# Eight-core six-block decoder: early value projection for the second half of heads, paced loads, router powers on GpSimd, and a new engine order

### Which function is being tuned?

```python
# block 3 (routed experts)
scores = jax.nn.softmax(logits.astype(jnp.float32), axis=-1)      # 8 experts
top_vals, idx = jax.lax.top_k(scores, K)
xs = xt[:, None, :] * weights[:, :, None]
...
for e in range(E):
    h = jax.nn.silu(jnp.einsum('tkd,hd->tkh', xs, w1[e]) + b1[e])
    x2 = jnp.einsum('tkh,dh->tkd', h, w2[e]) + b2[e]
    x3 = jnp.einsum('tkd,hd->tkh', xs, w3[e]) + b3[e]
    y = y + jnp.sum(x2 * x3 * mask[:, :, None], axis=1)
...
# block 4 (delta rule, 16 value heads of 64, 8 key heads)
mixed = hidden_states @ W_qkv.T                                     # then a causal conv of 4 taps
mixed = jax.nn.silu(y).transpose(0, 2, 1)
z = (hidden_states @ W_z.T).reshape(b, s, NVH, DV)
q, k, v = jnp.split(mixed, [KEY_DIM, 2 * KEY_DIM], axis=-1)
def step(Sst, inp):
    q_t, k_t, v_t, g_t, b_t = inp
    Sst = Sst * jnp.exp(g_t)[..., None, None]
    kv = jnp.einsum('bhkv,bhk->bhv', Sst, k_t)
    delta = (v_t - kv) * b_t[..., None]
    Sst = Sst + k_t[..., None] * delta[..., None, :]
    o = jnp.einsum('bhkv,bhk->bhv', Sst, q_t)
    return (Sst, o)
h_ = o * jax.nn.silu(z)
h_ = h_ * jax.lax.rsqrt(mean(h_ * h_) + EPS) * norm_weight
return h_ @ W_out.T
...
# block 6 (ternary experts): softmax over 8 experts, the top one is used
probs = jax.nn.softmax(h @ router_w.T, axis=-1)
```

### Which lines change?

In the delta block the second half of heads gets its own tile of values. Its projection (v_ps.1) goes to the lane's second bank after the lane's p.1, before the solves of half 0, where it had waited for the end of half 0 (keep_hT.0); high.0, which uses that bank next, waits for the SiLU. The loads are split into smaller named pieces with a semaphore each, and SyncE, after x and the constants, issues a piece only when the piece two before it has landed; the users wait for their own piece. In both routers the exponential is e raised to a power on GpSimd, and the sum is a step of VectorE. The window mask moves into a region that is reused later, and MERGE is a new string for all four engines.

```diff
@@ -38,15 +38,15 @@
         "gpsimd": "root prob rstd"},
     "routed": {
         "tensor": "xT_ps first_ps xsT_ps.0 xsT_ps.1 h_ps.0 x3_ps.0 h_ps.1 x3_ps.1 x2_ps.0 x2_ps.1 z_ps",
-        "scalar": "xT sh exp xsT.0 xsT.1 hT.0 hT.1",
-        "vector": "xn top sub sh rsum score best place sel0 sel x3.0 x3.1 prod.0 prod.1 y.0 y.1 y.2 z x_new stats.0 stats.1 stats.2",
-        "gpsimd": "xs.0 xs.1 rstd"},
+        "scalar": "xT sh xsT.0 xsT.1 hT.0 hT.1",
+        "vector": "xn top sub sh sum rsum score best place sel0 sel x3.0 x3.1 prod.0 prod.1 y.0 y.1 y.2 z x_new stats.0 stats.1 stats.2",
+        "gpsimd": "power xs.0 xs.1 rstd"},
     "delta": {
         "tensor": "xT_ps ba_ps v_ps.0 z_ps.0 gram.0 keys.0 gram.1 keys.1 "
-                  "low.0 high.0 first.0 second.0 solve0.0 carry.0 solve1.0 output.0 turn_h.0 out.0 v_ps.1 z_ps.1 "
+                  "v_ps.1 low.0 high.0 first.0 second.0 solve0.0 carry.0 solve1.0 output.0 turn_h.0 out.0 z_ps.1 "
                   "low.1 high.1 first.1 second.1 solve0.1 carry.1 solve1.1 output.1 turn_h.1 out.1",
-        "scalar": "xT ba silu_v.0 silu_z.0 decay.0 gather.0 decay.1 gather.1 keep_low.0 join_high.0 keep_q.0 join.0 keep_u0.0 keep_u1.0 square.0 keep_hT.0 "
-                  "silu_v.1 silu_z.1 keep_low.1 join_high.1 keep_q.1 join.1 keep_u0.1 keep_u1.1 square.1 keep_hT.1",
+        "scalar": "xT ba silu_v.0 silu_z.0 decay.0 gather.0 decay.1 gather.1 silu_v.1 keep_low.0 join_high.0 keep_q.0 join.0 keep_u0.0 keep_u1.0 square.0 keep_hT.0 "
+                  "silu_z.1 keep_low.1 join_high.1 keep_q.1 join.1 keep_u0.1 keep_u1.1 square.1 keep_hT.1",
         "vector": "xn n.0 p.0 n.1 p.1 again.0 sub.0 gate.0 squares.0 mean.0 add_x.0 again.1 sub.1 gate.1 squares.1 mean.1 add_x.1 stats.0 stats.1 stats.2",
         "gpsimd": "rows.0 beta.0 rows.1 beta.1 root.0 scale_h.0 root.1 scale_h.1 rstd"},
     "biased": {
...
@@ -146,14 +147,19 @@
         self.loads[name] = (sem, pairs)
         return sem, 16 * len(pairs)
 
-    def issue(self, queue, names):
+    def issue(self, queue, names, ahead=None):
+        begun = []
         for name in names.split():
             sem, pairs = self.loads[name]
+            if ahead and len(begun) >= ahead:
+                queue.wait_ge(*begun[-ahead])
             for dst, src in pairs:
                 queue.dma_start(dst, src).then_inc(sem, 16)
-
-
-LANE, EARLY = 22528, 14848
+            begun.append((sem, 16 * len(pairs)))
+
+
+
+LANE, EARLY, AHEAD = 22528, 14848, 2
 SEQUENCE = ("first", "window", "context", "routed", "delta", "biased", "quantised")
 
 
...
@@ -583,7 +589,8 @@
     parts = [T.early(f"routed_{n}", [3, E * 128], BF16) for n in ("b2_parts", "b3_parts")]
     weights = T.mem.load("routed_in", [
         (T.iota8[:, :], A["iota8"]), (gate[:, :], A["L0_ffn_gateT"]), (b1[:, :], A["L0_ffn_b1T"]),
-        *((w[:, :, :], A[f"L0_ffn_{n}"]) for w, n in ((w1, "w1T"), (w2, "w2T"), (w3, "w3T"), (sw1, "sw1T"), (sw2, "sw2T"), (sw3, "sw3T")))])
+        *((w[:, :, :], A[f"L0_ffn_{n}"]) for w, n in ((sw1, "sw1T"), (sw2, "sw2T"), (sw3, "sw3T")))])
+    w1_in, w2_in, w3_in = (T.mem.load(f"routed_{n}", [(w[:, :, :], A[f"L0_ffn_{n}T"])]) for w, n in ((w1, "w1"), (w2, "w2"), (w3, "w3")))
     of = lambda buf, h: buf[:, 4 * h:4 * h + 4, :]
     T.bias_parts = parts
 
...
@@ -623,6 +630,8 @@
 
         def h_ps(h):
             def step(b):
+                if h == 0:
+                    pe.wait_ge(*w1_in)
                 pe.wait_ge(*st.done("scalar", "hT.0" if h else "xsT.0", b))
                 matmuls(bank(T, b, 0), h, lambda e: w1[:, e, :], lambda e: xsT[b][:, e, :]).then_inc(st.tensor[b], 1)
             return step
...
@@ -690,7 +697,7 @@
                 nc.gpsimd.tensor_tensor(of(xs[b], h), xn[b][:, :].unsqueeze(1).to_broadcast([128, 4, 128]),
                                         score[b][:, 4 * h:4 * h + 4].unsqueeze(2).to_broadcast([128, 4, 128]), ALU.mult).then_inc(st.gpsimd[b], 1)
             return step
-        return {"xs.0": make_xs(0), "xs.1": make_xs(1), **row_roots(nc, T, pool, st)}
+        return {**powers(nc, T, pool, st, score), "xs.0": make_xs(0), "xs.1": make_xs(1), **row_roots(nc, T, pool, st)}
 
     def vector(dve):
         def make_sh(b):
...
@@ -728,6 +735,13 @@
     return {"tensor": tensor, "scalar": scalar, "vector": vector, "gpsimd": gpsimd}
 
 
+def powers(nc, T, pool, st, score):
+    def power(b):
+        pool.wait_ge(*st.done("vector", "sub", b))
+        nc.gpsimd.tensor_tensor(score[b][:, :], T.euler[:, :], score[b][:, :], ALU.pow).then_inc(st.gpsimd[b], 1)
+    return {"power": power}
+
+
 def route(nc, T, dve, st, score, best, tiny, place):
 
     def find_top(b):
...
@@ -738,8 +752,12 @@
         dve.wait_ge(*st.done("vector", "top", b))
         nc.vector.tensor_scalar(score[b][:, :], bank(T, b, 1, 0, 8), tiny[b][:, 0:1], None, ALU.subtract).then_inc(st.vector[b], 1)
 
+    def sum_(b):
+        dve.wait_ge(*st.done("gpsimd", "power", b))
+        nc.vector.tensor_reduce(tiny[b][:, 1:2], score[b][:, :], AX, ALU.add).then_inc(st.vector[b], 1)
+
     def rsum(b):
-        dve.wait_ge(*st.done("scalar", "exp", b))
+        dve.wait_ge(*st.done("vector", "sum", b))
         nc.vector.reciprocal(tiny[b][:, 2:3], tiny[b][:, 1:2]).then_inc(st.vector[b], 1)
 
     def make_score(b):
...
@@ -804,6 +822,7 @@
     D_.n = [T.all_lanes(1024 * h, [8, 128]) for h in HALVES]
     D_.gd = [T.all_lanes(2048 + 1024 * h, [8, 128]) for h in HALVES]
     D_.v, D_.y, D_.z = (T.all_lanes(4096 + 512 * k, [8, 64]) for k in range(3))
+    D_.values = [D_.v, keep("delta_values", [128, B, 8, 64])]
     D_.norm = [keep(f"delta_norm{h}", [128, B, 8]) for h in HALVES]
     conv = A["L1_attn_conv"]
     D_.small_in = T.mem.load("delta_small_in", [
...
@@ -812,11 +831,11 @@
         *((D_.tap_rows[8 * k:8 * k + 8, :], conv[k:k + 1, 0:1024].rearrange("o (c p) -> (o c) p", c=8)) for k in range(4)),
         (D_.after[:, :], A["after"]), (D_.upto[:, :], A["upto"]), (D_.causal[:, :], A["causal"]),
         (D_.nw[0:64, :], A["L1_attn_norm_weight"]), (D_.nw[64:128, :], A["L1_attn_norm_weight"])])
-    D_.taps_in = T.mem.load("delta_taps_in", [
-        *((D_.raw[k][:, :], A["L1_attn_WqkvT"][:, 1024 + 512 * k:1536 + 512 * k]) for k in range(2)),
-        *((D_.wv[:, k, :], conv[k:k + 1, 1024:2048].to_broadcast([128, 1024])) for k in range(4))])
-    D_.weights_in = T.mem.load("delta_in", [(D_.wqk[:, :], A["L1_attn_WqkvT"][:, 0:1024]), (D_.wz[:, :], A["L1_attn_WzT"]),
-                                            (D_.wout[:, :, :], A["L1_attn_WoutT"])])
+    D_.raw_in = T.mem.load("delta_raw_in", [(D_.raw[k][:, :], A["L1_attn_WqkvT"][:, 1024 + 512 * k:1536 + 512 * k]) for k in range(2)])
+    D_.wv_in = [T.mem.load(f"delta_wv_in{k}", [(D_.wv[:, k, :], conv[k:k + 1, 1024:2048].to_broadcast([128, 1024]))]) for k in range(4)]
+    D_.wqk_in = T.mem.load("delta_wqk_in", [(D_.wqk[:, :], A["L1_attn_WqkvT"][:, 0:1024])])
+    D_.wz_in = T.mem.load("delta_wz_in", [(D_.wz[:, :], A["L1_attn_WzT"])])
+    D_.wout_in = T.mem.load("delta_wout_in", [(D_.wout[:, :, :], A["L1_attn_WoutT"])])
 
 
 class Holder:
...
@@ -855,16 +874,16 @@
                     pe.wait_ge(*quant.done("vector", "borders"))
                     pe.wait_ge(*st.done("scalar", "ba", b))
                 else:
-                    pe.wait_ge(*st.done("scalar", "keep_hT.0", b))
+                    pe.wait_ge(*st.done("vector", "p.1", b))
                 for k in range(4):
-                    mm = nc.tensor.matmul(bank(T, b, 0), D_.xT[:, b, k:k + 128], D_.wv[:, k, 512 * h:512 * h + 512], start=(k == 0), stop=(k == 3))
+                    mm = nc.tensor.matmul(bank(T, b, h), D_.xT[:, b, k:k + 128], D_.wv[:, k, 512 * h:512 * h + 512], start=(k == 0), stop=(k == 3))
                 mm.then_inc(st.tensor[b], 1)
             return step
 
         def z_ps(h):
             def step(b):
-                pe.wait_ge(*D_.weights_in)
-                pe.wait_ge(*st.done("scalar", f"silu_v.{h}", b))
+                pe.wait_ge(*D_.wz_in)
+                pe.wait_ge(*st.done("scalar", "keep_hT.0" if h else "silu_v.0", b))
                 nc.tensor.matmul(bank(T, b, 0), D_.xT[:, b, 3:131], D_.wz[:, 512 * h:512 * h + 512], start=True, stop=True).then_inc(st.tensor[b], 1)
             return step
 
...
@@ -911,8 +930,7 @@
             def step(b):
                 pe.wait_ge(*inverse.done("vector", f"placed.{h}"))
                 pe.wait_ge(*st.done("scalar", f"keep_low.{h}", b))
-                if h:
-                    pe.wait_ge(*st.done("vector", "add_x.0", b))
+                pe.wait_ge(*(st.done("vector", "add_x.0", b) if h else st.done("scalar", "silu_v.1", b)))
                 for i in range(8):
                     for q in range(4):
                         rows = slice(32 * q, 32 * q + 32)
...
@@ -949,7 +967,7 @@
                 pe.wait_ge(*st.done("scalar", f"silu_v.{h}", b))
                 pe.wait_ge(*st.done("scalar", f"join.{h}", b))
                 for i in range(8):
```

(62 more changed lines are left out.)

3 lines of the change are left out of this document (removed).

### What did one profiled run look like?

One profiled execution on the slowest core, in us unless ns is written; L12 is line 12 of the kernel. 1 busy time (PEld: TensorE's weight loads), 2 busy tenths in 40 slices (PEclk: granted clock), 3 DMA queues, 4 the chain that ended last, 5 costly groups with the idle time before them and its releaser, 6 DMA issues.

```text
span 385.7 us, 9303 instructions; the slowest of 8 cores (374.8 to 385.7 us)
## 1 busy us (share of the span) xinstructions
PE 339.8 (88%) x3853; PEld 259.9 (67%) x3853; DVE 235.9 (61%) x625; ACT 218.7 (57%) x473; POOL 102.5 (27%) x100
## 2 busy tenths in 40 slices
PE   3988186999899999999586699999999999999995
PEld 3346164878888875444235599777766987789995
DVE  4898549487554776929899732555012359973456
ACT  3488353267894623665976852426453554679740
POOL 2000016546452501088707000105302044010000
PEclk9978877599899999999988555599999999999998
DMA  6839980000000000000020000000000000000001
GB/s 164 235 90 230 175 238 3 2 0 2 3 1 2 2 0 3 0 0 0 14 27 3 4 6 0 2 2 2 3 3 2 3 3 0 3 2 2 2 0 29
DMA packets 11125, 12.13 MB, mean 31 GB/s; under 512 B 3350, under 2 KB 8774, under 8 KB 11084
## 3 DMA queue, kind: packets, MB, share of 16 engines
q1 hardware_dynamic: 10364, 11.22, 11.9%
q10 hardware_dynamic: 720, 0.33, 0.3%
HBM read 11.27 MB, written 0.27 MB: 30 GB/s over the span
## 4 chain that ended last, share of the span: by engine, by line
PE 66%; DVE 17%; ACT 5%; issue 5%; POOL 4%; DMA 1%; DVEq 0%; SPq 0%; ACTq 0%
PE ps L860 7%; PE ps L595 6%; PE ps L1624 4%; PE ps L1615 4%; PE ps L977 3%; PE ps L952 3%; PE ps L960 2%; PE ps L994 2%; PE ps L278 2%; PE ps L969 2%; PE ps L221 2%; POOL all_lanes L1123 2%; PE ps L1488 2%; DVE window_p L347 2%; PE ps L880 2%
## 5 line engine op out<-in xcount | busy, mean ns | idle before, releaser
L197 POOL TENSOR_TENSOR rstd<-spread,minus_half 128x1 f32<-128x1 f32 x24 | 13.6, 570 | 122.8 <-DVE spread L190 122.6
L1130 POOL TENSOR_TENSOR delta_norm<-delta_norm,minus_half 128x8 f32<-128x8 f32 x8 | 13.1, 1640 | 82.1 <-DVE delta_norm L1189 82.1
L860 PE MATMUL ps<-delta_wv,delta_xT 128*128 128x512 f32 x64 | 30.3, 618 | 0.0
L1155 DVE TENSOR_TENSOR all_lanes<-ps,all_lanes 128x512 f32<-128x512 f32 x32 | 20.0, 678 | 8.4 <-PE ps L891 7.8
L860 PEld LDWEIGHTS ps<-delta_wv,delta_xT 128*128 128x128 f32 x64 | 12.3, 199 | 13.8 <-issue 13.7
L1115 POOL TENSOR_TENSOR all_lanes<-delta_upto,delta_gl 128x512 f32<-128x512 f32 x16 | 16.1, 1038 | 16.9 <-DVE delta_beta L1243 16.9
L1123 POOL TENSOR_TENSOR all_lanes<-all_lanes,delta_beta 128x1024 f32<-128x1024 f32 x8 | 15.0, 1896 | 13.6 <-ACT all_lanes L1034 13.6
L1321 DVE SCALAR_TENSOR_TENSOR delta_qk<-ps,delta_taps,delta_qk 128x508 f32<-128x508 f32 (+2 forms) x24 | 17.5, 729 | 1.1 <-ACT delta_qk L1302 0.9
L880 PE MATMUL ps<-all_lanes,delta_after 128*128 128x512 f32 x32 | 17.5, 630 | 0.0
L977 PEld LDWEIGHTS ps<-all_lanes 128*128 128x128 f32 x128 | 16.6, 209 | 1.3 <-issue 0.4
L977 PE MATMUL ps<-all_lanes 128*128 128x64 f32 x128 | 17.5, 295 | 0.0
(11 more groups left out here) (300 smaller groups left out, 942.3 us busy)
## 6 DMA issues: line engine op xcount, KB each, us to landing
delta_wv<-in_L_attn_conv SPq DMA_DIRECT2D x4, 512.0 KB, 16.9
quant_n<-in_L_ffn_expert_w SPq DMA_DIRECT2D x1, 1024.0 KB, 7.1
early_context_wkv<-in_L_xattn_Wkv SPq DMA_DIRECT2D x1, 512.0 KB, 5.7
routed_w<-in_L_ffn_w1T SPq DMA_DIRECT2D x1, 512.0 KB, 6.0
routed_w<-in_L_ffn_w2T SPq DMA_DIRECT2D x1, 512.0 KB, 6.9
routed_w<-in_L_ffn_w3T SPq DMA_DIRECT2D x1, 512.0 KB, 7.6
early_delta_raw<-in_L_attn_WqkvT SPq DMA_DIRECT2D x2, 256.0 KB, 10.5
delta_wqk<-in_L_attn_WqkvT SPq DMA_DIRECT2D x1, 512.0 KB, 18.7
```

The source lines that it names most:

```text
L197: nc.gpsimd.tensor_tensor(T.rstd[:, b:b + 1], T.spread[:, b:b + 1], T.minus_half[:, 0:1], ALU.pow).then_inc(st.gpsimd[b], 1)
L860: mm = nc.tensor.matmul(bank(T, b, 0), D_.xT[:, b, k:k + 128], D_.wv[:, k, 512 * h:512 * h + 512], start=(k == 0), stop=(k == 3))
L1155: mm = nc.vector.tensor_tensor(by_key_head(out[h][:, b, :, :])[:, :, r, :, :], product, by_key_head(D_.gd[h][:, b, :, :])[:, :, r, :, :], ...
```

### What were the times without the change?

| | |
|---|---|
| three timed runs | 385.26, 389.26, 444.81 us (median 389.26) |
| the profiled execution, its own time | 387.66 us |
| its span on the slowest core (core 5) | 385.7 us |
| spans of the eight cores | 374.8 to 385.7 us |
| PE busy | 339.8 us (88%), 3853 matmuls |
| PEld busy | 259.9 us (67%) |
| DVE busy | 235.9 us (61%) |
| ACT busy | 218.7 us (57%) |
| POOL busy | 102.5 us (27%) |
| DMA | 12.13 MB, nearly all in the first 58 us |

### Faster or slower?

New time over old: 0.935, so faster.

The kernel after takes 362.95 us (median of four runs, 362.17 to 364.01) against 389.55 us (median of four) for the kernel before: a ratio of 0.935 with a 95% interval of 0.927 to 0.944, about 25 us less. In some executions of the kernel before and of every experiment, though in none of the four of the kernel after, one or more cores hold the low clock far longer and set the time (444.81 us is one of the four before); the ratios and intervals leave such executions out.

A forecast was written before the change was run, and what follows sets the result against it. TensorE was taken as the bound, busy 88% of the span and carrying 66% of the chain of waits. Early projection 11 us, load hole 3 and routers 1 sum to 15 us off about 387: 372 us, range 357 to 385.

The forecast's parts named there:

- long matmuls just ahead of the small ones bring the clock back earlier: Solves, 220 to 240 us: 512-column matmuls ahead of small ones give back up to 9 us, of which 4 us counted.
- The feared way, a projection that runs at 1.2 GHz: Projections at clock 0.50 take 7 us instead of 3.6, delaying low.0; paced loads arrive late; about 396 us; slower chance 0.06.
- 3 us from the hole at 40 us: An 8.84 us hole in the chain at 40.5 us, under heaviest loads, shrinks with two pieces under way: 3 us.
- routers 1 us, most is off the chain: Routers: moving exponentials off ScalarE removes 1.28 us function switches, but a GpSimd power costs 1.64 us; mostly off-chain: 1 us.

### Why the time was right, and which steps behind it were not

The time, 363 us, lay in the forecast range of 357 to 385 us, nearer its low end. The forecast change was 15 us and the measured one about 25, and three of the terms behind it were wrong in size or in kind. That the time still fell into the range is in part luck: half of the gain, 12.4 us, is there before the delta stage starts, and comes from the new order of the steps with the powers in it, while the forecast gave 4 us to the loads and the powers and nothing to the order.

**The main cause.** No part of the change makes this gain alone. In the old order of steps the routers' powers alone gave a ratio of 1.001 (0.995 to 1.006), the paced loads alone 0.990 (0.978 to 1.002), and the early projection alone made the kernel some 38 us slower (426.3 against 388.6 us). Yet in the kernel after, undoing the powers costs 16 us (378.9 us) and undoing the early projection 32 us (395.3 us). What was gained comes from the new order of the steps together with the two parts it was laid out for: 12.4 us by the end of the routed stage, 11.9 us from the last gram matrix to the end of the delta stage (115.1 us instead of 126.9), where TensorE's clock is at 1.2 GHz for 13.7 us instead of 41.0, and some 2 us behind it, where less of the next block's work is left. Two places of it are shown by runs: ScalarE is rid of its exchange of tables in the router blocks, and one of the four projections of half 1 stands among the small solve matmuls. When that one projection was moved ahead to the other three, with no work added or taken, the kernel went from 363 to 410.7 us: some 13 us of it on every core, the rest on the 11 of 32 cores that kept the low clock far longer.

**The step "long matmuls just ahead of the small ones bring the clock back earlier" failed.** The prediction gave the early projection 11 us: 7 for filling idle time of PE near 200 to 220 us, 4 for the clock. The sum is close, the parts are not: from the last gram matrix to the end of the delta stage 11.9 us are gained, 4.5 of them idle time of PE and 7 of them busy time, though more matmuls of the next block stand there; the clock is at 1.2 GHz for 13.7 us instead of 41.0. The 4 us had been cut from up to 9 because VectorE's inverse for half 1 would end the waits; it does not, as on core 0 PE waits for about 1 us in all from 220 us to the end of the stage. And the way by which the clock was to come back is wrong. Long matmuls (512 columns) ahead of the solves don't hold the clock through them. With all four ahead it was at 0.50 from 208 to 211 us on, for 44 us on six cores and for 133 and 140 us on two. In the old order with only the projections early, one ahead of the small matmuls and three between the first of them, it fell 3 to 7 us after the last projection, for 37 to 136 us. In the kernel before the late projections ran in the solves, and the clock came back there, at 239 to 250 us. The kernel after has the projection of lane 1 at 210 to 216 us, and the clock is back at 213 to 221 us on all cores. Computing that projection again at about this place, in the kernel with all four ahead, ended the low stretch at 221 to 224 us on all eight cores, and seven of them took 360 to 365 us, where six had taken 369 to 372 without it. So the placing of a piece of work that had to be done anyway decided how long the solves ran at the low clock. From the start of the solves to the end of the stage the kernel after needs 20.2 us less.

By the Trainium skill (TensorE: Matmul & The Clock Gate, Part 1, The HAM clock gate), activity releases TensorE's throttle and an idle engine gets the low clock. The return of the clock during the projection agrees; the stretches in which PE was busy for 25.00 of 25 us with small matmuls and the clock still read 0.50 do not, and there the measurement decides.

**The feared way, a projection that runs at 1.2 GHz, came true for one lane and was the good one.** The prediction priced projections at the low clock as a loss, 7 us each instead of 3.6. Lane 1's did take 6.15 us on core 0, and the clock came back while it ran.

**The step "3 us from the hole at 40 us" was a mistaken source.** In the old order PE stood for 3.1 to 8.8 us at 40 to 49 us on seven of eight cores, and pacing the loads removed that and ended the routed stage 6.6 us earlier. On core 5 the queue of instructions moved no packet from 38.5 to 46.1 us and one from 46.1 to 49.4 us, while the load queue was busy throughout; PE went on at 49.3 us. That fits a fetch of instructions held up behind load packets, which was not isolated. In the new order PE has no such hole of over 2.4 us with unpaced loads, and pacing hurts: small loads queue behind large ones that must land first, VectorE waits 3.8 us for the norm weight and PE's window stage stands with it. Without the pacing the routed stage ended 4.3 us earlier and the kernel took 359.5 us. So the 3 us that the forecast gave to the pacing did not come from it; the intervals of the two kernels overlap, so that it costs time is shown for the routed stage alone. The front of the kernel is 12.4 us shorter in spite of the pacing, not through it.

**The step "routers 1 us, most is off the chain" was mis-sized for the kernel after.** It read the exponentials' price in the old order, and there it was right: alone, they give nothing. In the new order they are worth 16 us. The forecast set one power (1.64 us) against one table load (1.28 us) and held most of it to be off the chain. In the order of after with exponentials on ScalarE there are 28 loads instead of 14, and several of 1.28 us follow each other on the chain, between the SiLU of one lane and the exponential of the next. The Trainium skill states the same price, 1283 ns, for a switch to a function of another set (ScalarE activation tables: per-element evaluation and per-set limits, What a function is on this engine); the traces agree with 1.28 us.

**What stays open.** How much of the 12.4 us of the front belongs to which steps of the new order was not tried. Nor is it shown why a few cores lose the clock a second time, near 257 us, or get it back only at 341 and 348 us, while others with the same program don't; computing lane 1's projection again did not change that, as 12 of 40 cores still took 389 us or more. The 32 us of the late projection are in part the price of an order that was not laid out for it, and so may be the 16 us of the powers.

### What carries over to other kernels?

When work is moved out of a stretch of small matmuls, read the granted clock of that stretch on all cores, not only the busy share: here it was a step of long matmuls among them, after the clock had fallen, and not those ahead of them, that ended the low clock, and one left in place was worth some 13 us on every core and 48 us on the slowest. A part that gains nothing alone can be worth 16 us in an order laid out for it, and the other way round, so undo parts in the final kernel before dropping or keeping them. Limiting the loads under way ended the routed stage 6.6 us earlier in one order and 4.3 us later in the other, where a small load that VectorE waited for stood behind large ones, so look at who waits for the small loads first.

### What did the runs show of the hardware?

TensorE's granted clock can stay at 1.2 GHz with PE busy without a break: 25.00 us busy of 25 on all eight cores of one kernel, and up to 140 us at the low level on a core. Eight cores that run one program can part at one point: in the kernel with all four projections ahead, six got the clock back at 252 to 256 us and two at 341 and 348 us, which made 369 to 372 us out of the one and 405 to 409 us out of the other. With 8 long matmul instructions added that compute nothing new, seven cores took 360 to 365 us, where the six that got the clock back early had taken 369 to 372. In two of the kernels here ScalarE had 26 and 10 table loads of 1.28 us and took the same time, 387.2 and 388.4 us.
